# GpSimd's split moved ahead of Newton in the first quad, and the node layer's variance moved from ScalarE to VectorE

**Trace summary.** The page is one execution under the profiler, slowest core; times in us unless marked ns, Lnnn a source line. Parts: engine busy times, 40 slices in busy tenths (PEclk is TensorE's granted clock), DMA queues, the critical chain, the costliest instruction groups (busy, mean ns, idle before and its releaser), DMA issues.

```text
span 693.1 us, 25705 instructions
## 1 busy us (share of the span) xinstructions
PE 670.1 (97%) x10822; PEld 537.4 (78%) x10822; DVE 646.3 (93%) x690; ACT 643.8 (93%) x967; POOL 463.4 (67%) x825
## 2 busy tenths in 40 slices
PE   7798999999999999999999999999999999999995
PEld 5576888888888788888878887878888888887763
DVE  6896999999999999999999999999999999999992
ACT  6886999999999999999999999999999999999993
POOL 2756677668777667867767786766687777668312
PEclk9898999999999999999999999999999999999997
DMA  5736767666766766676766577676567757655620
GB/s 182 190 95 149 169 146 185 154 150 142 181 171 148 178 149 145 155 183 150 170 161 152 147 164 182 144 181 155 149 145 174 180 140 185 156 149 125 158 65 17
DMA packets 176387, 106.01 MB, mean 153 GB/s; under 512 B 54928, under 2 KB 165520, under 8 KB 176272
## 3 DMA queue, kind: packets, MB, share of 16 engines
q1 hardware_dynamic: 174688, 104.04, 62.1%
q10 hardware_dynamic: 1584, 0.33, 0.2%
HBM read 72.89 MB, written 31.46 MB: 151 GB/s over the span
## 4 chain that ended last, share of the span: by engine, by line
PE 85%; DVE 6%; DMA 4%; issue 1%; POOL 1%; ACT 1%; SPq 1%; POOLq 0%; ACTq 0%; DVEq 0%
PE up L809 34%; PE msg L829 31%; DVE z L684 5%; PE p L783 3%; PE p L858 2%; PE p L845 2%; PE p L846 2%; PE p L772 2%; PE p L765 2%; PE p L766 2%; PE p L852 2%; PE p L838 2%; DMA store_r<-rT 1%; DMA gmov<-store_ab 1%; DMA rwa<-store_r 1%
## 5 line engine op out<-in xcount | busy, mean ns | idle before, releaser
L684 DVE TENSOR_TENSOR z<-up,rwa 128x1024 f32<-128x1024 f32 x512 | 595.7, 1217 | 27.5 <-PE up L809 23.5
L530 ACT ACTIVATE g<-z 128x1024 f32<-128x1024 f32 x512 | 528.8, 1064 | 24.1 <-DVE z L684 15.7
L809 PE MATMUL up<-gmov,lsta 114*128 114x512 f32 x1024 | 317.1, 428 | 9.4 <-issue 3.4
L829 PEld LDWEIGHTS msg<-g,wsel 128*32 128x32 f32 x8192 | 218.1, 110 | 46.9 <-issue 35.5
L829 PE MATMUL msg<-g,wsel 128*32 128x129 f32 x8192 | 253.1, 275 | 0.3 <-ACT g L530 0.3
L809 PEld LDWEIGHTS up<-gmov,lsta 114*128 114x128 f32 x1024 | 180.5, 197 | 59.5 <-issue 19.8
L337 POOL TENSOR_TENSOR sq<-abT 128x512 f32<-128x512 f32 x31 | 32.3, 1042 | 125.2 <-ACT abT L474 110.9
L362 POOL TENSOR_TENSOR nt<-nt,ve 128x128 f32<-128x128 f32 x93 | 43.0, 462 | 7.3
L361 POOL TENSOR_TENSOR nt<-y 128x128 f32<-128x128 f32 x93 | 37.2, 400 | 15.9 <-DVE y L618 11.1
L363 POOL TENSOR_TENSOR nt<-newton_c,nt 128x128 f32<-128x128 f32 x93 | 37.2, 400 | 7.3
L346 POOL TENSOR_TENSOR ab_hl<-ab,ab_hl 128x512 fp32r<-128x512 f32 x31 | 40.3, 1299 | 2.5
(11 more groups left out here) (113 smaller groups left out, 660.3 us busy)
## 6 DMA issues: line engine op xcount, KB each, us to landing
gmov<-store_ab SPq DMA_DIRECT2D x63, 512.0 KB, 5.4
store_ab<-ab_hl SPq DMA_DIRECT2D x32, 512.0 KB, 3.6
gmov<-store_ab SPq DMA_DIRECT2D x63, 256.0 KB, 5.7
xin<-in_xw SPq DMA_DIRECT2D x32, 320.0 KB, 5.9
lsta<-store_s SPq DMA_DIRECT2D x128, 64.0 KB
store_s<-s_hl SPq DMA_DIRECT2D x31, 256.0 KB, 3.5
out_x<-outs SPq DMA_DIRECT2D x32, 128.0 KB, 2.6
rwa<-store_r SPq DMA_DIRECT2D x32, 64.0 KB, 1.9
```

What stands on the lines that cost most here:

```text
L530: nc.scalar.activation(g[:, slot, :, 0:D], z[:, slot], ACT.Gelu).then_inc(g_done, 1)
L684: nc.vector.tensor_tensor(z[:, u % Z_RING], up[k.unit(u) % U_RING][:], rv.unsqueeze(2).to_broadcast([128, TILES, D]), ALU.mult).then_inc(z ...
L809: last = nc.tensor.matmul(up[n % U_RING][:, 4 * par:4 * par + 4, :].rearrange("q t f -> q (t f)"), selector[:, h], gmov[pair][0:K_ROWS, 2 ...
L829: last = nc.tensor.matmul(msg[32 * c:32 * c + 32, 0:D + 1], ws[:, at0:at0 + 32], g[:, u % Z_RING, tile, 0:D + 1], start=(u % 8 == 0 and tl ...
```

**Starting point.**

| what | value |
|---|---|
| time, median of three runs | 695.42 us |
| profiled execution, its own time | 695.3 us |
| its span | 693.1 us |
| busy: TensorE, VectorE, ScalarE, GpSimd | 97%, 93%, 93%, 67% |
| VectorE busy from 102 to 300 us | 192.04 of 198 us |
| granted TensorE clock from 60 to 81 us, and from 102 to 660 us | 0.89, 1.00 |
| one scale of a unit on VectorE, one Gelu on ScalarE | 1217 ns, 1064 ns |
| one square of `hpre` on ScalarE, and the read of its accumulator | 294 ns, 187 ns (two of each a quad) |

**Computes.**

```python
def _mlp(x, W1, b1, g, beta, W2, b2):
    h = x @ W1 + b1
    mu = jnp.mean(h, axis=-1, keepdims=True)
    var = jnp.var(h, axis=-1, keepdims=True)
    h = (h - mu) * jax.lax.rsqrt(var + LN_EPS) * g + beta
    h = jax.nn.gelu(h, approximate=False)
    return h @ W2 + b2
...
ei = jnp.broadcast_to(slots[:, :, None, :], (b, n, n, d))
ej = jnp.broadcast_to(slots[:, None, :, :], (b, n, n, d))
edge_out = _mlp(jnp.concatenate([ei, ej], axis=-1), We1, be1, ge, bge, We2, be2)
w = adjacency * (1.0 - jnp.eye(n, dtype=slots.dtype))
messages = jnp.einsum('bij,bijd->bid', w, edge_out)
delta = _mlp(jnp.concatenate([slots, messages], axis=-1), Wn1, bn1, gn, bgn, Wn2, bn2)
return slots + delta
```

**Patch.** In the first quad's iteration GpSimd runs `split(2)` ahead of `newton(2)`; in all later ones it stays behind `normalise`. ScalarE's `node_variance` is gone. VectorE runs two bn_stats on `hpre`, one for each half, behind the scale of unit 11, and two bn_aggr behind that of unit 12, and GpSimd reads the variance from their output `mv`.

```diff
--- before.py
+++ after.py
@@ -168,8 +168,8 @@
         ms = sb("ms", [128, 2, GS])
         mT = sb("mT", [128, 2, 128])
         hpre = sb("hpre", [128, 2, D])
-        hsq = sb("hsq", [128, 2, D])
-        var = sb("var", [128, 2])
+        stats = sb("stats", [128, 2, 6])
+        mv = sb("mv", [128, 2, 2])
         vpe = sb("vpe", [128, 2])
         rstd = sb("rstd", [128, 2])
         n1 = sb("n1", [128, 2, D])
@@ -212,7 +212,7 @@
 
         ms_done = [sem(f"ms_done{n}") for n in range(2)]
         mT_full, mT_done = sem("mT_full"), sem("mT_done")
-        h_full, h_read, var_done = sem("h_full"), sem("h_read"), sem("var_done")
+        h_full, h_read, stats_done, mv_done = sem("h_full"), sem("h_read"), sem("stats_done"), sem("mv_done")
         rstd_done, n1_done, n1T_full, g2_done = sem("rstd_done"), sem("n1_done"), sem("n1T_full"), sem("g2_done")
         y_full, out_done = sem("y_full"), sem("out_done")
 
@@ -416,8 +416,8 @@
 
             def normalise(k):
 
-                pool.wait_ge(var_done, k.count())
-                nc.gpsimd.tensor_tensor(vpe[:], var[:], eps[:], ALU.add).then_inc(pool_rstd, 1)
+                pool.wait_ge(mv_done, k.count())
+                nc.gpsimd.tensor_tensor(vpe[:], mv[:, :, 1], eps[:], ALU.add).then_inc(pool_rstd, 1)
                 pool.wait_ge(pool_rstd, k.count())
                 nc.gpsimd.tensor_tensor(rstd[:], vpe[:], minus_half[:], ALU.pow).then_inc(rstd_done, 1)
                 pool.wait_ge(rstd_done, k.count())
@@ -454,11 +454,13 @@
                         pool.wait_ge(fold_done, 1)
                     node_bias(k - 1)
                     residual(k - 1)
+                if k.c == 0:
+                    split(k + 2)
                 if (k + 2).exists():
                     newton(k + 2)
                 if (k - 1).exists():
                     normalise(k - 1)
-                if (k + 2).exists():
+                if k.c and (k + 2).exists():
                     split(k + 2)
 
             schedule(iteration)
@@ -513,16 +515,6 @@
                     act.wait_ge(y_full, (k - 1).count())
                 nc.scalar.activation(g2T[:].rearrange("q a f -> q (a f)"), p[:, 0:256], ACT.Gelu,
                                      bias=w2[:, BGN_C:BGN_C + 1], scale=w2[:, GN_C:GN_C + 1]).then_inc(g2_done, 1)
-
-            def node_variance(k):
-
-                act.wait_ge(h_read, k.count())
-                if (k - 1).exists():
-                    act.wait_ge(pool_rstd, (k - 1).count())
-                for a in range(2):
-                    last = nc.scalar.activation(hsq[:, a], hpre[:, a], ACT.Square, scale=D ** -0.5,
-                                                accum_out=var[:, a:a + 1])
-                last.then_inc(var_done, 1)
 
             def edge_gelu(k, u):
                 act.wait_ge(z_done, k.unit_count(u))
@@ -585,8 +577,6 @@
                         scaled_abT(k + 2)
                     if u == 3 and (k - 1).exists():
                         copy_messages(k - 1, 1)
-                    if u == 10 and (k - 1).exists():
-                        node_variance(k - 1)
                     if u == 10 and k.exists():
                         copy_messages(k, 0)
                     if u == 11 and (k + 2).exists():
@@ -665,6 +655,16 @@
                     dve.wait_ge(n1_done, (k - 1).count())
                 nc.vector.tensor_tensor(hpre[:].rearrange("q a f -> q (a f)"), p[:, 0:256],
                                         vb[:].rearrange("q a f -> q (a f)"), ALU.add).then_inc(h_read, 1)
+
+            def node_stats(k):
+                dve.wait_ge(h_read, k.count())
+                nc.vector.bn_stats(stats[:, 0], hpre[:, 0])
+                nc.vector.bn_stats(stats[:, 1], hpre[:, 1]).then_inc(stats_done, 1)
+
+            def node_mean(k):
+                dve.wait_ge(stats_done, k.count())
+                nc.vector.bn_aggr(mv[:, 0], stats[:, 0])
+                nc.vector.bn_aggr(mv[:, 1], stats[:, 1]).then_inc(mv_done, 1)
 
             def finish(k):
                 dve.wait_ge(y_full, k.count())
@@ -754,6 +754,10 @@
                         first_guess(k + 2)
                     if u == 10 and (k - 1).exists():
                         node_sum(k - 1)
+                    if u == 11 and (k - 1).exists():
+                        node_stats(k - 1)
+                    if u == 12 and (k - 1).exists():
+                        node_mean(k - 1)
 
             schedule(iteration)
```

**Outcome.** The kernel now needs 0.86% more time.

The changed kernel takes 699.88 us, the median of five runs (699.27 to 701.3), against 694.18 us for five runs of the kernel before (690.83 to 695.55; the three of the first table and two more). The ratio is 1.0086, with a 95% interval of 1.006 to 1.0113: slower by 0.9%. The profiled execution took 699.27 us and has a span of 697.1 us; before it was 693.1 us.

The account below looks back on a forecast made before the run. The prediction took TensorE, VectorE and ScalarE as nearly full in steady quads, with TensorE also waiting for VectorE's scales through the ring of three. Its sum was 695.4 + 7.8 - 5.0 = 698.2 us, range 690.5 to 704.

Parts of the forecast that it names:

- That the time would rise, to 698.2 us between 690.5 and 704: Whole kernel: 695.4 + 7.8 - 5.0 = 698.2 us; slower 0.53, within 0.2% 0.14, faster 0.33.
- That the place ahead of unit 12's scale is what costs: Steady quads: unit 15 needs unit 12's scale freed, and two bn_stats, 0.40 us, stand ahead of that scale on VectorE.
- The price of each instruction: VectorE: 0.20 us for each bn_stats of 128 columns, 0.08 us for each bn_aggr, estimated from an addition's 0.33 us pitch.
- How much of the 0.40 us reaches the end: Of the bn_stats time before unit 12, about 0.25 us a quad was expected to count, +7.8 us over 31 quads.
- That the bn_aggr cost nothing: The two bn_aggr behind unit 12, 0.16 us a quad, were expected to fit in VectorE's gaps.
- That ScalarE's relief is worth nothing: ScalarE loses its squares, but hardly anything waits for ScalarE, so nothing was counted.
- That the start gains 5.0 us, 2.8 for the idle time and 2.2 for the low clock: Split first in the first quad: -2.8 us of TensorE idle time, -2.2 us for not resuming at the low clock.
- The rival that VectorE's idle time would take in all four instructions: VectorE's 0.5 us of slack absorbs all four, leaving only the start's gain: 690.5 us; faster was given 0.33.
- The rival that VectorE is simply full: Theory from the follow-ups: all extra VectorE work counts, 0.56 us a quad more, wherever it stands; no chance was given.

**Why the prediction was right, and what it mis-sized.**

The kernel became slower by 0.9% (ratio 1.0086, 1.006 to 1.0113), because the two bn_stats, 0.39 us a quad, stand ahead of a scale that TensorE waits for: the undisturbed quad went from 20.24 to 20.62 us, which is 0.38 us, nearly the whole of them, and from 100 to 650 us TensorE's waits for a scale went from 0.8 us in 2 places to 9.2 us in 29. The reordered split at the start, 4.3 us when it was measured alone, gave back a little under half of that.

- **That the time would rise, to 698.2 us between 690.5 and 704.** It came to 699.88 us. The direction and the range held; the rise was forecast at 2.8 us and is 6.0 us by the ratio (4.2 to 7.8), or 5.7 us between the medians.
- **That the place ahead of unit 12's scale is what costs.** This held. `up` is a ring of three, unit 15 needs the scale of unit 12, and the message sums and the next quad's first units follow unit 15 on TensorE without a gap until VectorE waits for unit 4. So a loop runs from the scale of unit 4 along VectorE to that of unit 12, and from there along TensorE to unit 4 of the next quad. With the split first and only the two bn_stats added behind unit 11, read by nobody, a quad takes 20.62 us, against 20.25 us without them; with the two bn_aggr behind unit 12 as well, 20.62 us again.
- **The price of each instruction.** 0.20 us for a bn_stats and 0.08 us for a bn_aggr were estimated from the pitch (start to start) of another VectorE operation, which was read as 0.33 us where the two starts named, 329.70 and 330.04, are 0.34 us apart. The trace has 0.20 and 0.19 us, and 0.16 us for both bn_aggr. The Trainium skill, VectorE: DVE Perf Modes, section "The TRN2 errata", gives 58 cycles and one for each column at 0.96 GHz for an operation from SBUF to SBUF; an estimate by it is 0.19 us for 128 columns and 0.07 us for six, and the trace agrees in the pitch (0.20 and 0.19; 0.09 and 0.07), while the durations of single ones are longer, 0.28 us for a bn_stats and 0.15 to 0.17 us for a bn_aggr.
- **How much of the 0.40 us reaches the end: the step that missed.** The prediction let 0.25 us a quad through, 7.8 us in all. It is 0.38 us in the undisturbed quad and 0.35 us in the mean of 26 (20.32 to 20.67), so 9.1 us over these alone; with the statistics moved and the split left behind Newton, the kernel took 704.03 us, 9.3 us more by the ratio 1.0134 (6.4 to 12.1). VectorE's gaps (0.18 us before the scale of unit 0, 0.21 us before that of unit 4) lie behind unit 12, past the point where TensorE is released, and they can't absorb what stands before it. The prediction gives no working for its 0.25 us: it does not say which gap should take in the other 0.15 of the 0.40 us.
- **That the bn_aggr cost nothing.** They fill the gap before the scale of unit 0, which is gone with them and back at 0.19 us without them.
- **That ScalarE's relief is worth nothing.** With ScalarE's squares kept and the same four instructions added to VectorE the kernel took 699.19 us, a ratio of 1.0078 (1.0052 to 1.0104), against 1.0086 (1.006 to 1.0113) with the squares gone: no difference that can be seen, though one of about 2 us would lie within the intervals. This also rules out the later variance as the cause, since GpSimd has it early there.
- **That the start gains 5.0 us, 2.8 for the idle time and 2.2 for the low clock.** The mechanism held: the split starts at the copy of `ab`, the load is issued right after the last scale of quad 0 rather than 3.8 us later, and TensorE's idle time of 3.42 us is gone. With the split alone put first the kernel took 689.43 us, a ratio of 0.9938, so 4.3 us less (2.9 to 5.7). The two terms can be told apart in the traces, by the time from the copy of `ab` to the first `hpre`. It is 21.40 us in the kernel before, 18.10 us in the changed one, and 20.63 us with the statistics moved and the split left behind Newton, where TensorE was idle for 3.12 us at the same place and its granted clock stayed at 1.00. So the idle time is worth about 2.5 us. In the kernel before the granted clock was 0.50 from 58 to 64 us; this adds the other 0.8 us, of which 0.3 us is the longer idle time, and the quad behind it took 22.44 instead of 20.24 us, so the low clock cost about 2.7 us in that execution. It cost nothing where the clock stayed at 1.00, so that this term holds for some executions only. In 26 executions of the kernel before, the 13 with a mean granted clock of 0.987 or less took 694.65 us in the median and the other 13 took 693.13 us; how many of them had the low clock at this place is not shown.

The rival that VectorE's idle time would take in all four instructions, for 690.5 us (its own terms, 695.4 - 5.0, give 690.4), fell by the same loop. The rival that VectorE is simply full fell too: with the split first, the four instructions behind units 13 and 14 cost 0.23 us a quad, against 0.37 us behind units 11 and 12, and leaving out the bn_aggr saved nothing. With them behind units 13 and 14 the ring held TensorE at a second place, at unit 2 of the next quad for the scale of unit 15. What was not tried is a place outside both, among units 0 to 3 of the next quad, or a variance on a third engine.

The Trainium skill, Perfetto Trace Analysis, section "Optimization Strategy", says that the same gap repeating on the engine that should be saturated can mean too little PSUM for the next tile. The trace agrees: in the changed kernel TensorE waits 29 times from 100 to 650 us, 0.32 us in the one at 351.30 us, for a tile of a ring of three. A longer ring was not tried.

**What to carry to other kernels.**

When two engines feed each other through a short ring, find on each the points where it waits for the other: idle time between two such points can be filled, and work ahead of the point that releases the other engine is paid in full, even if both engines show a few per cent of idle time. Relief for an engine that nobody waits for pays for none of it. A gain at the start should be read in two terms, the wait that is gone and the clock behind it, because the second may not be there in every run.

**What was not expected of the hardware.**

After nearly the same idle time of TensorE at the same place, 3.42 and 3.12 us, the granted clock from 56 to 64 us was 0.61 in one execution, with 0.50 from 58 to 64 us, and 1.00 in the other, and the six products that followed took 2.90 and 1.64 us. What decides between the two is not shown.
